# Attention recommender: a loop body of six 32-sample steps from three groups' layers, with one layer's values product in 64x64 tiles and block matrices laid by DMA

### What does this kernel compute?

```python
e = emb_table[x + OFFSETS]                 # (B=2048, F=24, E=128) float32, table 24000 x 128
att = e
for l in range(3):
    Q, K, V = ((att @ W[l]).reshape(B, F, 2, 64) for W in (Wq, Wk, Wv))
    scores = einsum('bfhd,bghd->bhfg', Q, K)
    probs = softmax(scores, axis=-1)
    att = einsum('bhfg,bghd->bfhd', probs, V).reshape(B, F, E) + att
att_out = att.reshape(B, F * E) @ final_w
d = e.reshape(B, F * E)
h = relu(d @ W1 + b1);  h = relu(h @ W2 + b2)          # 32 hidden
return sigmoid(att_out + sigmoid(h @ W3 + b3))
```

### What was edited?

A loop iteration now has six steps of 32 samples. Step k works on layer 2 - k % 3 of half k // 3, and layer l belongs to group i - l, so that three groups are under way. A step's products run on 32 samples. The blocks are laid by four DMAs from the queue of SyncE, padded to 32 columns, and read at 24. For layer 0 (`HALVES`) a block matrix holds two samples, and its product is four 64x64 tiles of 48 columns. The final residual product goes to TensorE, with `fwT` as a third set of mark columns. ScalarE writes a copy of the embeddings ordered by field, and the DNN product reads it. PSUM has one scores bank, two output banks, four keys banks and one values bank, filled twice a step.

```diff
-    NS = 4
-    ITB = NS * SB
+    PS = 2 * SB
+    GS = 2 * PS
+    NP = 2 * L
+    HALVES = (0,)
+        keys_ps = pb("keys_ps", [P, H, 2, 512])
+        values_ps = pb("values_ps", [P, 512])
+        out_ps = pb("out_ps", [P, 2, 512])
+        scores_ps = pb("scores_ps", [P, 512])
+        def at(k):
+            return LASTL - k % L, k // L
...
+            def step(i, k):
...
+                for q in range(QB):
+                    r = slice(q * Q, (q + 1) * Q)
+                    at_block = q % 2 if lay in HALVES else q
+                    sp.dma_start(blocks[lay][r, at_block, :, :], probsT[r, lay, :, :]).then_inc(blocks_done[lay], 16)
...
+            def out_product(i, k):
...
+                for jt in range(JT):
+                    if lay in HALVES:
+                        for c in range(2):
+                            r = slice(c * 2 * Q, (c + 1) * 2 * Q)
+                            for h in range(H):
+                                last = nc.tensor.matmul(
+                                    out_ps[h * DH:(h + 1) * DH, c, jt * 2 * F:(jt + 1) * 2 * F],
+                                    values[r, lay, jt, h * DH:(h + 1) * DH],
+                                    blocks[lay][r, :, h * JT + jt, 0:F], start=True, stop=True)
...
+            def mark_products(i, k):
...
+                        last = nc.tensor.matmul(
+                            residual_ps[q * Q:(q + 1) * Q, c, :], mark_w[:, H, :],
+                            by_quad[:, q, c * (JT // 2):(c + 1) * (JT // 2), :], start=True, stop=True)
...
+                            marks_ps[q * Q:(q + 1) * Q, h * JT * F:(h + 1) * JT * F], mark_w[:, h, :],
+                            by_quad[:, q, :, :], start=True, stop=True)
...
-                                eT[:, :, :, f], start=(m == 0), stop=(m == FM - 1))
+                        last = nc.tensor.matmul(dnn_ps[q * Q:(q + 1) * Q, :], w1_sb[:, f, :], e_fields[:, f, :],
+                                                start=(m == 0), stop=(m == FM - 1))
...
+            def step(i, k):       
+                lay, p = at(k)
+                i1, k1 = back(i, k, 1)
+                i3, k3 = back(i, k, L)
+                if lay != LASTL and there(i3, k3):
+                    out_product(i3, k3)
+                if there(i1, k1):
+                    scores(i1, k1)
+                if lay == LASTL and there(i, k):
+                    mark_products(i, k)
+                if k == NP - 1 and there(i, k):
+                    dnn_product(i)
+                if there(i, k):
+                    pe.wait_ge(low_done[lay], count(i, k))
+                    keys_product(i, k, 0)
+                if turns(i, k):
+                    turn_rows(i, k)
+                if there(i, k):
+                    if lay != LASTL:
+                        values_product(i, k, 0)
+                    keys_product(i, k, 1)
+                    if lay != LASTL:
+                        values_product(i, k, 1)
...
-                    for q in range(QB):
-                        p = slice(q * Q, (q + 1) * Q)
-                        last = nc.scalar.copy(blocks[p, b % 3, :, q, :], probsT[p, b % 2, :, 0:F])
-                    last.then_inc(blocks_done, 1)
...
+                nc.scalar.copy(e_fields[:, :, s * SB:(s + 1) * SB],
+                               inputs[0][:, s // 2, s % 2 * SB:(s % 2 + 1) * SB, 0:F].rearrange(
+                                   "p b f -> p f b")).then_inc(fields_done, 1)
...
-                nc.vector.tensor_tensor(weighted[:, s % 2, :, :], attT[:, s, :, 0:F],
-                                        fwT[:].unsqueeze(1).to_broadcast([P, SB, F]),
-                                        ALU.mult).then_inc(weighted_done, 1)
...
-                nc.vector.reduce_sum(att_part[:, bass.ds(i * ITB + s * SB, SB)], weighted[:, s % 2, :, :],
-                                     axis=AX.X).then_inc(part_done, 1)
```

More of the change, by code:

```diff
@@ L89, in sem, with layer_sems @@
             return ctx.enter_context(nc.semaphore(name))
+        def layer_sems(name):
+            return [sem(f"{name}{lay}") for lay in range(L)]
         cst = sb("cst", [P, P + HID + 3 + QB * Q])
@@ L119, in attention_recommender_kernel @@
         ids = sb("ids", [P, NG], i32)
[L120 to L142, removed]
+        ids_now = sb("ids_now", [P, NSET * GPS], i32)
+        rows = sb("rows", [P, NSET * GPS, E])
+        inputs = [sb(f"input{lay}", [P, 2, PS, Q]) for lay in range(L)]
+        e_fields = sb("e_fields", [P, F, GS])
+        high = sb("high", [P, 2, PS * F], f32r)
+        low = sb("low", [P, 2, PS * F], f32r)
+        keys = sb("keys", [P, H, PS, F])
+        values = sb("values", [P, 2, JT, E])
+        centred = sb("centred", [P, G, F])
+        probs = sb("probs", [P, 2, GM, Q])
+        probsT = sb("probsT", [P, 2, G, Q])
+        blocks = [sb(f"blocks{lay}", [P, 2 if lay in HALVES else QB, G, Q]) for lay in range(LASTL)]
+        marks = sb("marks", [P, GM, F])
+        marked = sb("marked", [P, GM, F])
+        mark_sum = sb("mark_sum", [P, GM])
+        row_max = sb("row_max", [P, G])
+        row_sum = sb("row_sum", [P, G])
+        row_inv = sb("row_inv", [P, GM])
+        mark_part = sb("mark_part", [P, B // PS, GM])
+        quad_part = sb("quad_part", [P, B // PS - 2, JT])
         h1_part = sb("h1_part", [P, B])
@@ L171, in attention_recommender_kernel @@
         m_copied = sem("m_copied")
+        w3_done = sem("w3_done")
         ids_copied = sem("ids_copied")
[L173 to L176, removed]
+        gathered = [sem(f"gathered{s}") for s in range(NSET)]
         rows_turned = sem("rows_turned")
@@ new lines, in attention_recommender_kernel, with back, there, count @@
+        mark_w_ps = keys_ps[:, 1, 0, 0:H * F].rearrange("p (h f) -> p h f", h=H)
+        marks_ps = values_ps[:, 0:G * F]
+        residual_ps = out_ps[:, :, HALF:HALF + JT // 2 * F]
+        dnn_ps = values_ps[:, 0:GS]
+        def at(k):
+            return LASTL - k % L, k // L
+        def back(i, k, d):
+            return i + (k - d) // NP, (k - d) % NP
+        def there(i, k):
+            lay, _ = at(k)
+            return not isinstance(i, int) or 0 <= i - lay < NI
+        def count(i, k):
+            lay, p = at(k)
+            return i * 2 + (p + 1 - 2 * lay)
@@ new lines, in full_before, with before, next_step, turns @@
+        def full_before(i, k):
+            for d in range(1, 4 * NP):
+                j, m = back(i, k, d)
+                if m % L and there(j, m):
+                    return j, m
+            return None
+        def before(i, k):
+            for d in range(1, 4 * NP):
+                j, m = back(i, k, d)
+                if there(j, m):
+                    return j, m
+            return None
+        def next_step(i, k):
+            return (i, k + 1) if k + 1 < NP else (i + 1, 0)
+        def turns(i, k):
+            return [] if k % L or isinstance(i, int) and i >= NI else [NSET // 2 * (k // L) + s for s in range(2)]
@@ L254, in _ @@
                 sp.dma_start(b2_sb[p, :], b2[:, None]).then_inc(tail_loaded, 16)
+            def step(i, k):
+                i1, k1 = back(i, k, 1)
+                lay, p = at(k1)
+                if lay == LASTL or not there(i1, k1):
+                    return
+                i4, k4 = back(i1, k1, L)
+                if there(i4, k4):
+                    sp.wait_ge(out_done[lay], count(i4, k4))
+                    sp.sem_inc(blocks_free, 1)
+                sp.wait_ge(probs_turned[lay], count(i1, k1))
+                sp.sem_inc(blocks_free, 1)
+                for q in range(QB):
+                    r = slice(q * Q, (q + 1) * Q)
+                    at_block = q % 2 if lay in HALVES else q
+                    sp.dma_start(blocks[lay][r, at_block, :, :], probsT[r, lay, :, :]).then_inc(blocks_done[lay], 16)
+            for i in range(3):
+                for k in range(NP):
+                    step(i, k)
+            with sp.Fori(3, NI) as i:
+                for k in range(NP):
+                    step(i, k)
+            for i in range(NI, NI + LASTL):
+                for k in range(NP):
+                    step(i, k)
             sp.wait_ge(y_done, 1)
@@ L289, in _ @@
             pool.wait_ge(ids_ready, NG // P)
             with pool.Fori(1, NI) as i:
-                gather_iteration(i, False)
+                gather_group(i, False)
         @block.tensor
         def _(pe):
[L296 to L315, removed]
+            def out_product(i, k):
+                lay, p = at(k)
+                pe.wait_ge(blocks_done[lay], count(i, k) * BLOCK_DMAS)
+                pe.wait_ge(values_copied[lay], count(i, k) * 2)
+                earlier = full_before(i, k)
+                if earlier:
+                    pe.wait_ge(att_done[at(earlier[1])[0]], count(*earlier))
+                if k % L == 1:
+                    i0, k0 = back(i, k + 2, 0)
+                    if turns(i0, k0):
```

(267 more changed lines are left out.)

544 lines of the change are left out of this document (185 added, 359 removed).

### What did one profiled run look like?

The page is one execution under the profiler, slowest core; times in us unless marked ns, Lnnn a source line. Parts: engine busy times, 40 slices in busy tenths (PEclk is TensorE's granted clock), DMA queues, the critical chain, the costliest instruction groups (busy, mean ns, idle before and its releaser), DMA issues.

```text
span 1318.9 us, 63693 instructions
## 1 busy us (share of the span) xinstructions
PE 1305.3 (99%) x24799; PEld 1120.1 (85%) x24799; DVE 1146.6 (87%) x3353; ACT 1171.5 (89%) x3122; POOL 396.3 (30%) x424
## 2 busy tenths in 40 slices
PE   7999999999999999999999999999999999999998
PEld 5888888888888888888888888888888888888886
DVE  4888888898888888888988888888889888888888
ACT  5899889998899998899988999988999889999887
POOL 6422333223333123332133332233321333322300
PEclk9999999999999999999999999999999999999999
DMA  3100000000000000000000000000000000000000
GB/s 80 33 15 16 24 24 24 14 12 22 24 24 19 13 16 24 24 24 14 12 22 24 24 20 12 16 24 24 24 14 12 22 24 24 20 12 16 24 2 3
DMA packets 18103, 26.94 MB, mean 20 GB/s; under 512 B 10240, under 2 KB 11928, under 8 KB 18076
## 3 DMA queue, kind: packets, MB, share of 16 engines
q0 software_dynamic: 12288, 25.19, 7.3%
q1 hardware_dynamic: 5788, 1.37, 0.5%
HBM read 26.53 MB, written 0.01 MB: 20 GB/s over the span
## 4 chain that ended last, share of the span: by engine, by line
PE 98%; DVE 1%; DMA 0%; SPq 0%; issue 0%; ACT 0%; ACTq 0%
PE keys_ps L344 36%; PE values_ps L357 17%; PE out_ps L317 16%; PE scores_ps L331 14%; PE dnn_ps L379 6%; PE turn_ps L303 5%; PE values_ps L364 4%; DMA b_sb<-in_L_rec_b_dram 0%; PE scores_ps L404 0%; PE out_ps L404 0%; PE dnn_ps L422 0%; PE dnn_ps L454 0%; PE turn_ps L447 0%; PE keys_ps L404 0%; DVE logit L826 0%
## 5 line engine op out<-in xcount | busy, mean ns | idle before, releaser
L278 POOL DMA_INDIRECT rows<-in_L_rec_emb_table_dram,ids_now x384 | 387.6, 1009 | 782.8 <-PE turn_ps L303 675.1
L537 ACT COPY blocks<-probsT 32x192 f32<-32x192 f32 x1024 | 357.7, 349 | 46.0 <-DVE probsT L682 37.1
L344 PE MATMUL keys_ps<-high,mT_high 128*128 128x384 f32 x768 | 299.6, 390 | 0.6 <-DVE low L655 0.6
L344 PE MATMUL keys_ps<-high,mT_low 128*128 128x384 f32 x768 | 259.1, 337 | 0.0
L344 PE MATMUL keys_ps<-low,mT_high 128*128 128x384 f32 x768 | 258.9, 337 | 0.0
L317 PE MATMUL out_ps<-blocks,values 128*64 128x96 f32 x4096 | 225.5, 252 | 0.0
L317 PEld LDWEIGHTS out_ps<-blocks,values 128*64 128x64 f32 x4096 | 177.4, 136 | 47.2 <-issue 30.9
L563 ACT COPY keys<-keys_ps 128x384 f32<-128x384 f32 x384 | 181.6, 473 | 12.7 <-PE keys_ps L344 2.4
L568 ACT COPY keys<-keys_ps 128x384 f32<-128x384 f32 x384 | 184.6, 481 | 4.2 <-PE keys_ps L344 0.5
L547 ACT ACTIVATE probs<-centred 128x192 f32<-128x192 f32 x384 | 140.1, 365 | 34.9 <-DVE centred L718 18.4
L517 ACT COPY values<-values_ps 128x512 f32<-128x512 f32 x256 | 153.3, 599 | 14.9 <-PE values_ps L357 14.8
(11 more groups left out here) (110 smaller groups left out, 1839.8 us busy)
## 6 DMA issues: line engine op xcount, KB each, us to landing
rows<-in_L_rec_emb_table_dram,ids_now POOLq DMA_INDIRECT x384
w_sb<-in_L_rec_W_dram SPq DMA_DIRECT2D x1, 384.0 KB
x_int<-in_r_x_dram SPq DMA_DIRECT2D x1, 192.0 KB, 2.7
wq_sb<-in_L_rec_Wq_dram SPq DMA_DIRECT2D x1, 192.0 KB
wk_sb<-in_L_rec_Wk_dram SPq DMA_DIRECT2D x1, 192.0 KB
wv_sb<-in_L_rec_Wv_dram SPq DMA_DIRECT2D x1, 192.0 KB
cst<-consts_dram SPq DMA_DIRECT2D x1, 145.5 KB, 2.5
b_sb<-in_L_rec_b_dram SPq DMA_DIRECT2D x8, 0.1 KB
```

The lines of the kernel that those rows point to most:

```text
L278: nc.gpsimd.indirect_dma_start(out=rows[:, s * GPS + k, :], out_offset=None, in_=emb_table, in_offset=bass.IndirectOffsetOnAxis(ap=ids_now ...
L344: last = nc.tensor.matmul(keys_ps[:, h, 0:ROWS], m_part[:, lay, h, :], in_part[:, c % 2, :], start=(n == 0), stop=(n == len(passes) - 1))
L537: last = nc.scalar.copy(blocks[p, b % 3, :, q, :], probsT[p, b % 2, :, 0:F])
```

### What were the times without the change?

| what | value |
|---|---|
| time, median of 3 runs | 1320.8 us |
| span of the profiled execution | 1318.9 us |
| TensorE (PE) busy | 1305.3 us (99%) |
| ScalarE (ACT) busy | 1171.5 us (89%) |
| VectorE (DVE) busy | 1146.6 us (87%) |
| GpSimd (POOL) busy | 396.3 us (30%) |
| chain that ended last, by engine | PE 98%; DVE 1% |
| chain that ended last, by line | keys 36%, values 17%, output 16%, scores 14%, DNN 6%, turned rows 5%, marks 4% |
| granted TensorE clock | 9 (0.9 or more of full) in all 40 slices |

### What was expected?

TensorE was taken to bound the kernel over the whole loop. From 1320 us, savings of 54, 21 and 22 us less 18 lost make 79 us, some 10 us are given back: 1250 us, range 1200 to 1300.

### Faster or slower?

New time over old: 0.9653, so faster.

The changed kernel takes 1275.0 us (median of 4 runs, 1273.95 to 1275.65) against 1320.6 us: ratio 0.9653, 95% interval 0.9640 to 0.9667.

The account below looks back on a forecast made before the run.

Parts of the forecast that it names:

- right about the way: Whole kernel: the change makes it faster, chance 0.88; within 0.2% 0.02, slower 0.10.
- The DNN product: TensorE's 48 DNN instructions per 64 samples: contiguous reads cut 2.4 us to 0.72, saving 54 us in all.
- The 64x64 tiles: One layer's blocks product on TensorE: 128 instructions of half the columns save 0.65 us, 21 us in all.
- I expect no wait there: Product reading the blocks: no wait, with over a step of about 6 us against a 2.5 us landing.
- Worth nothing by itself: ScalarE's block copies, 349 ns x1024: hidden behind TensorE, so moving them to the DMA queue alone gains nothing.
- Fill, drain and one bank: Two more groups of filling and draining, and second values product's waits for one PSUM bank: some 10 us back.
- The way to a slower kernel that was named: Values and scores banks: TensorE waits about 0.6 us in 192 steps, tiles win nothing; about 1385 us; slower 0.10.
- Fewer changes of kind: Keys matmuls: batches of 32 samples make about seven fewer starts, each 0.10 us longer, saving 22 us in all.
- The marks: Marks with residual product on TensorE: 0.47 us four times becomes about 1.2 us twice, 18 us lost.
- TensorE's work: TensorE's own pieces in the loop: 79 us less in all.
- what is given back: Filling, draining and values bank waits: some 10 us returned from the saving.
- the point: Whole kernel: predicted time 1250 us.

### Why was the prediction right about the way, and by what path it came near the size?

**The main cause.** In the old loop TensorE ran without a gap, and its own work per 64 samples fell from 40.3 to 36.3 us. The largest part that was isolated is the DNN product's operand: read contiguously from a field-ordered copy, its 48 instructions take 0.68 us; read 32 words apart they take 2.00 us, and the kernel then takes 1316.7 instead of 1275.0 us. Taken back alone, it costs 41.7 of the 45.5 us that the change brought. TensorE's other savings, 2.7 us a group or some 85 us, were about what new waits and the two ends of the run took back (84 us). The ends are what the run takes beyond 32 times one group's time in the loop.

**The DNN product: right, with one cause too many.** It was forecast to fall from 2.4 to 0.72 us because its reads become contiguous, 54 us in all. The piece did fall to 0.68 us, but 0.4 of the 1.7 us are there with the strided reads too, when the 48 instructions run in one stretch; the read order alone is worth 1.3 us a group, 41.7 us on the clock. The trace has 42 ns an instruction at 32 words and 14 ns contiguous. The Trainium skill ("SBUF — State Buffer", section "Door 1: The DMA port swizzle") gives SBUF 16-byte lines, with a penalty for each access that crosses to a new line, and four float32 words as the stride that is free. The trace agrees: 32 words cost three times the contiguous read.

**The 64x64 tiles: the product got faster, the kernel did not.** The forecast was 0.65 us a group, 21 us in all, for one layer's output in four 64x64 tiles. Its products took 3.24 us a group before and take 2.27 now. With that layer put back in 128x64 tiles they take 2.95, so the tiles alone are worth 0.68 us, and the rest goes with the larger steps. But that kernel took 1268.5 us, 6.6 less. One group in the loop stayed at 37.1 us, since TensorE's waits for blocks fell from 0.83 to 0.24 us: what it saves there it waits. The tiles also add 64 matmul instructions and as many weight loads to each group, and the ends are 7.6 us longer with them.

**"I expect no wait there": the step that failed.** The argument was that more than a step of about 6 us lies between the turned probabilities and the product that reads the blocks, against a landing of 2.5 us. Both sides were off, as one product in the loop shows. The turning ends at 604.02 us and TensorE is ready for the product at 608.30 (0.53 us before it starts), 4.3 us later. The blocks take 4.7 us: SyncE issues four DMAs one after the other, 0.58 us each, so the last issue begins at 605.92, and its data have landed 2.78 us after that. So TensorE waited 0.83 us a group in the loop, 27 us in all. With two of the four DMAs left out the kernel took 1235.8 us: 30 us less in the loop, where the waits were gone, and 12 less in the ends.

**"Worth nothing by itself": true of the old kernel, misleading for the new.** Moving the block copies off ScalarE was priced at zero because they hid behind TensorE. Where they were put in the new order they did not hide: with the copies on ScalarE again the kernel took 1491.6 us, and TensorE waited 152 us for ScalarE's values copies. Only one place for the copies in ScalarE's order was tried.

**Fill, drain and one bank: mis-sized.** Two more groups of filling and draining, and the waits for the one PSUM bank of the values, were put at some 10 us. The ends alone cost 57 us more. Waits for blocks are some 21 us of that (48.0 in the whole run, less 32 x 0.83). TensorE idles up to 7.6 us at a time there and works partly at the lower clock: the granted clock averaged 0.76 from 40 to 80 us and 0.82 in the last 54 us. That three groups in flight leave the first and last with too few neighbours to cover the way from scores to blocks is the likely reason, but was not tried. The 96 semaphore increments at the head of TensorE's program hold its first transpose until 15.6 us, where it came at 3.8 before and at 3.9 without them; in the kernel with 128x64 tiles taking them away brought 2.9 us of those, not 11.7. How the rest of the 57 us divides between idle time, clock and code loads was not isolated.

The one bank shows too: the weight loads of a step's second values product wait 0.17 us for ScalarE's copy of the first, and the second product takes 1.01 us where the first takes 0.89. Four times a group that is 0.5 us, an estimated 15 us in all, which TensorE's 36.3 us include. The way to a slower kernel that was named, TensorE waiting 0.6 us for this bank and the single scores bank in each step, did not come: in the loop its products waited for nothing but the blocks.

**Fewer changes of kind: right in the trace, not tried alone.** Batches of 32 samples were to save seven slow starts of a keys product, 0.7 us a group. The keys' pieces fell by about 1.15 us (12 x 1.24 to 6 x 1.25 + 6 x 1.04: six fewer slow starts of about 0.2 us, where seven of 0.1 were forecast), the turned rows by 0.6 and the scores by about 0.6, while values rose by 0.5. The marks rose by 0.4, against a forecast of 0.56. No run separated these.

So TensorE's work was under-forecast (79 us less against 4.0 x 32 = 128) and what is given back was too (10 against 84). That the point came out only 25 us low, inside the range, is in part luck: two errors offset each other.

### What carries over to other kernels?

When the engine that bounds a loop gets faster, price the next chain before counting the gain: here the way from scores through softmax, four serial DMA issues and a landing entered the chain that ends last (TensorE's share of it fell from 98 to 69%), and a faster product changed nothing any more. A short matmul that reads strided columns may cost three times one that reads contiguously (42 against 14 ns here), and an engine with room can make the copy. Deeper pipelining across groups is paid at both ends of the run, here 57 of the 102 us that the loop gained; with few iterations, count it.

### What did the hardware show that was not expected?

Whether TensorE's loop stays loaded depends on its place, and perhaps on its length. In the changed kernel 96 semaphore increments ahead of it are the difference between 27 instruction loads with 1275.0 us and 279 with 1522.1 us; with 64 matmul instructions and 64 weight loads fewer in an iteration it stays loaded without them (25 loads, 1265.5 us). That kernel's loop also stands at another place, so its length was not tried alone. Each load is 16.4 KB (4.57 MB / 279). The Trainium skill ("Runtime: NRT & Kernel Launch", section "Instruction fetch mechanics") gives TensorE 128 KiB of instruction memory, refilled in 16 KiB blocks. The size of a load agrees; no run shows the size of the memory. Why the same loop stays loaded at one place and is fetched anew, nine loads an iteration, at another stays open.

Issuing a DMA of 64 KB from SyncE takes 0.58 us, so of four in a row the last begins 1.8 us behind the first (604.10 to 605.92).
